# Second layer of a four-layer kernel: relative-bias rows and band gather 128 columns wide, GpSimd for the left parts, VectorE for the copies

## The diff under test

- The table for the bias rows has 128 columns instead of 256 (the left 128 columns were all the same). The eight products of a head have 128 columns each and fit in two fillings of the side bank instead of four.
- The copy of these rows out of PSUM goes from ScalarE (four of 128x512 a head) to VectorE (two of 128x512 a head), except for the first two heads.
- The store of the rows and the gather of the band move half as many columns. The skewed read of the bias stays 256 wide; it is issued at the end of the head's turn in the queue instead of the middle, one head earlier, into one of three bias buffers instead of two.
- GpSimd makes the left part of the bias (a 0/1 triangle times the first column of the rows, 128x1024) and adds it to the loaded bias (128x1024), for each head. VectorE's first add of a head waits for this instead of for the load.
- ScalarE's exponential of the left part reads the windows in SBUF instead of the gathered band, GpSimd masks it by the triangle (two of 128x512 a head), and VectorE's sum reads that. These steps come earlier in the order.

```diff
--- before.py
+++ after.py
@@ -265,7 +265,7 @@
     nc = c.nc
     ALL = HB * UT
     LAG = UT + 5
-    NQS, NKS, NB, NW, NP = 5, 4, 2, 3, 5
+    NQS, NKS, NB, NW, NP = 5, 4, 3, 3, 5
     FULL = STACK + NPART
     EDGE = BAND // 4
     FOUR = S // 4
@@ -278,9 +278,12 @@
         probsT = [c.sb(ctx, f"{tag}_probsT{j}", [P, S], F32)[:, :] for j in range(NP - 2)]
         probsT += [c.rolled[:, :, :].rearrange("p t d -> p (t d)"), c.xnT[:, :]]
         windows = [c.sb(ctx, f"{tag}_windows{j}", [P, UT, BAND], F32) for j in range(NW)]
-        bias_rows = [c.sb(ctx, f"{tag}_bias_rows{j}", [P, UT, BAND], F32) for j in range(2)]
+        bias_rows = [c.sb(ctx, f"{tag}_bias_rows{j}", [P, UT, P], F32) for j in range(2)]
         bias = [c.sb(ctx, f"{tag}_bias{j}", [P, UT, BAND], F32) for j in range(NB)]
-        band = c.sb(ctx, f"{tag}_band", [P, UT, BAND], F32)
+        band = c.sb(ctx, f"{tag}_band", [P, UT, P], F32)
+        ahead = [c.sb(ctx, f"{tag}_ahead{h}", [P, 4, P], F32) for h in range(2)]
+        below = c.sb(ctx, f"{tag}_below", [P, P], BF16)
+        first_bias = c.sb(ctx, f"{tag}_first_bias", [P, UT], F32)
         bandT = [c.sb(ctx, f"{tag}_bandT{j}", [P, 4, P], F32) for j in range(2)]
         left = [c.sb(ctx, f"{tag}_left{j}", [P, UT], F32) for j in range(3)]
         ident = c.sb(ctx, f"{tag}_ident", [P, P], BF16)
...
@@ -367,11 +374,11 @@
             return head if u == 0 and 0 <= head < HB else None
 
 
-        use_of = {("bias", x // 4, x % 4): x for x in range(8)}
+        use_of = {("bias", x // 2, x % 2): x for x in range(4)}
         step_chores = {}
         for n in STEPS:
-            for kind, x, offset in (("bias", 0, -2 * UT), ("bias", 1, 2 - 2 * UT), ("bias", 2, 3 - 2 * UT), ("bias", 3, 4 - 2 * UT),
-                                    ("max", 0, UT + 1), ("band", 0, UT + 6), ("band", 1, UT + 7), ("out", 0, OUT)):
+            for kind, x, offset in (("bias", 0, -2 * UT), ("bias", 1, 3 - 2 * UT), ("max", 0, UT + 1),
+                                    ("band", 0, UT + 6), ("band", 1, UT + 7), ("out", 0, OUT)):
                 head = head_at(n, offset)
                 if kind == "bias" and n < UT - 1:
                     head = 2 if x == n else None
@@ -399,9 +406,9 @@
                     sp.dma_start(k[j][0:STACK, :], key_stack(dram, head * DH)).then_inc(k_loaded[j], 16)
 
             def store_bias(head):
-                sp.wait_ge(side_freed, used("bias", head, 3))
-                j = (head - 2) % NB
-                after(sp, bias_loaded[j], 16 * ((head - 2) // NB + 1))
+                sp.wait_ge(side_freed, used("bias", head, 1))
+                if head >= 2:
+                    sp.wait_ge(bias_loaded[(head - 2) % NB], 16 * ((head - 2) // NB + 1))
                 sp.dma_start(rel["bias_rows"][head % 2], bias_rows[head % 2][:, :, :]).then_inc(bias_stored, 16)
 
             def skew_bias(head):
@@ -421,7 +428,6 @@
                 sp.wait_ge(windows_stored[head % NW], 32 * (head // NW + 1))
                 if head:
                     sp.wait_ge(side_freed, used("band", head - 1, 1))
-                after(sp, left_made, 2 * head)
                 sp.dma_start(band[:, :, :], rel["band_rows"][head % 2]).then_inc(band_loaded, 16)
 
             def place_max(head):
@@ -443,8 +449,6 @@
                 if head > 0:
                     place_max(head - 1)
                     gather_band(head - 1)
-                if 0 < head < HB - 1:
-                    skew_bias(head + 1)
                 if head < HB:
                     store_windows(head, 0)
                 if head + 3 < HB:
@@ -453,6 +457,8 @@
                     store_bias(head + 2)
                 if head < HB:
                     store_windows(head, 1)
+                if head + 2 < HB:
+                    skew_bias(head + 2)
 
         @block.gpsimd
         def _(pool):
@@ -476,6 +482,30 @@
                 nc.gpsimd.tensor_copy(v[head % 2][:, :, :, 0:DH], vh[:, :, head * UT * DH:(head + 1) * UT * DH]
                                       .rearrange("p m (t d) -> p m t d", t=UT)).then_inc(v_ready, 1)
 
+            def spread_bias(head):
+
+                rows = bias_rows[head % 2]
+                pool.wait_ge(bias_stored, 16 * (head + 1))
+                after(pool, bias_spread, 2 * head)
+                nc.gpsimd.tensor_copy(first_bias[:, :], rows[:, :, 0]).then_inc(bias_spread, 1)
+                pool.wait_ge(bias_spread, 2 * head + 1)
+                nc.gpsimd.tensor_tensor(rows[:, :, :], below[:, :].rearrange("p (z x) -> p z x", z=1).broadcast_to([P, UT, P]),
+                                        first_bias[:, :].rearrange("p (u z) -> p u z", z=1).broadcast_to([P, UT, P]), ALU.mult)                    .then_inc(bias_spread, 1)
+
+            def fill_bias(head):
+
+                j = head % NB
+                pool.wait_ge(bias_spread, 2 * (head + 1))
+                pool.wait_ge(bias_loaded[j], 16 * (head // NB + 1))
+                nc.gpsimd.tensor_tensor(bias[j][:, :, 0:P], bias[j][:, :, 0:P], bias_rows[head % 2][:, :, :], ALU.add)                    .then_inc(bias_filled, 1)
+
+            def mask_left(head, half):
+
+                pool.wait_ge(left_lit, 2 * head + half + 1)
+                nc.gpsimd.tensor_tensor(ahead[half][:, :, :], ahead[half][:, :, :],
+                                        below[:, :].rearrange("p (z x) -> p z x", z=1).broadcast_to([P, 4, P]), ALU.mult)\
+                    .then_inc(left_masked, 1)
+
             def finish(head):
                 over_u = recip[:, :].rearrange("p (u z) -> p u z", z=1).broadcast_to([P, UT, DH])
                 lefts = left[head % 3][:, :].rearrange("p (u z) -> p u z", z=1).broadcast_to([P, UT, DH])
@@ -497,6 +527,10 @@
                 nc.gpsimd.memset(windows[j][:, 0, 0:EDGE], NOWHERE).then_inc(edges_cleared, 1)
                 nc.gpsimd.memset(windows[j][:, UT - 1, BAND - EDGE:BAND], NOWHERE).then_inc(edges_cleared, 1)
             nc.gpsimd.memset(none[:, :], 0.0).then_inc(none_made, 1)
+            nc.gpsimd.memset(below[:, :], 1.0).then_inc(below_made, 1)
+            pool.wait_ge(below_made, 1)
+            nc.gpsimd.affine_select(out=below[:, :], in_=below[:, :], compare_op=ALU.is_gt, fill=0.0,
+                                    base=0, pattern=[[-1, P]], channel_multiplier=1).then_inc(below_made, 1)
             nc.gpsimd.tensor_copy(ident[:, :], c.ident[:, :]).then_inc(ident_made, 1)
             for j in range(2):
                 nc.gpsimd.memset(v[j][:, :, :, :], 0.0).then_inc(v_cleared, 1)
@@ -504,10 +538,21 @@
             for j in range(2):
                 nc.gpsimd.memset(v[j][:, :, :, DH:DH + 1], 1.0).then_inc(v_ones, 1)
             pool.wait_ge(none_made, 1)
+            pool.wait_ge(below_made, 2)
+            spread_bias(0)
+            spread_bias(1)
+            fill_bias(0)
             for head in range(HB + 2):
+                if head + 1 < HB:
+                    fill_bias(head + 1)
                 if head < HB:
+                    mask_left(head, 0)
                     split_max(head)
                     values(head)
+                if head + 2 < HB:
+                    spread_bias(head + 2)
+                if head < HB:
+                    mask_left(head, 1)
                 if head >= 2:
                     finish(head - 2)
             pool.wait_ge(head_done, HB)
@@ -600,9 +645,9 @@
             def bias_rows_of(head, x):
                 if x == 0:
                     pe.wait_ge(q_loaded[head % NQS], 16 * (head // NQS + 1))
-                for y in range(2):
-                    u = 2 * x + y
-                    last = nc.tensor.matmul(side_bank[:, y * BAND:(y + 1) * BAND], q[head % NQS][0:STACK, u * P:(u + 1) * P], rel["embk"],
+                for y in range(4):
+                    u = 4 * x + y
+                    last = nc.tensor.matmul(side_bank[:, y * P:(y + 1) * P], q[head % NQS][0:STACK, u * P:(u + 1) * P], rel["embk"],
                                             start=True, stop=True)
                 return last
 
@@ -610,7 +655,7 @@
                 if x == 0:
                     pe.wait_ge(band_loaded, 16 * (head + 1))
                 for y in range(4):
-                    last = nc.tensor.transpose(side_bank[:, y * P:(y + 1) * P], band[:, 4 * x + y, P:BAND], c.ident[:, :])
+                    last = nc.tensor.transpose(side_bank[:, y * P:(y + 1) * P], band[:, 4 * x + y, :], c.ident[:, :])
                 return last
 
             def chore(kind, head, x):
@@ -646,8 +691,8 @@
                 if t == 3:
                     last.then_inc(ffn_down, 1)
 
-            for x in range(8):
-                chore("bias", x // 4, x % 4)
+            for x in range(4):
+                chore("bias", x // 2, x % 2)
             for g in range(NC):
                 ffn_turn(g)
             for g in range(NC):
@@ -680,7 +725,7 @@
             def top(n, head, u):
                 if u == 0:
                     after(dve, max_split, 4 * (head - 1))
```

(73 more changed lines are left out.)

## What the kernel has to compute

```python
def _L1_attn_ref(x, mask, Wq, bq, Wk, bk, Wv, bv, Wo, bo, embK, embV):
    B, S, H, NH, MRP = (4, 128, 128, 16, 64)
    DK = H // NH

    def _rel_idx(seq_len):
        r = jnp.arange(seq_len)
        dist = r[None, :] - r[:, None]
        return jnp.clip(dist, -MRP, MRP) + MRP
    nb, seq_len, _ = x.shape
    idx = _rel_idx(seq_len)
    rk = embK[idx]
    rv = embV[idx]

    def proj(W, b):
        return (x @ W.T + b).reshape(nb, seq_len, NH, DK).transpose(0, 2, 1, 3)
    q = proj(Wq, bq)
    k = proj(Wk, bk)
    v = proj(Wv, bv)
    logits = jnp.einsum('bhqd,bhkd->bhqk', q, k) + jnp.einsum('bhqd,qkd->bhqk', q, rk)
    w = jax.nn.softmax(logits, axis=-1)
    out = jnp.einsum('bhqk,bhkd->bhqd', w, v) + jnp.einsum('bhqk,qkd->bhqd', w, rv)
    out = out.transpose(0, 2, 1, 3).reshape(nb, seq_len, NH * DK)
    return out @ Wo.T + bo
```

## Where the time went without the edit

| | |
|---|---|
| time, median of 3 runs | 917.96 us (913.21 to 967.01) |
| profiled execution, its span on the slowest core (core 6) | 915.2 us |
| spans of the 8 cores | 893.5 to 915.2 us |
| mean granted TensorE clock, core 6 | 0.927 |
| busy over the span: PE, DVE, ACT, POOL | 87%, 68%, 64%, 20% |
| 500 to 550 us (this phase): PE, DVE, ACT, POOL busy | 50.00, 40.58, 42.55, 5.83 us |
| the same 50 us: DMA engines' busy share, rate | 0.85, 245 GB/s |

### One profiled run, no edit

One profiled execution on the slowest core, in us unless ns is written; L12 is line 12 of the kernel. 1 busy time (PEld: TensorE's weight loads), 2 busy tenths in 40 slices (PEclk: granted clock), 3 DMA queues, 4 the chain that ended last, 5 costly groups with the idle time before them and its releaser, 6 DMA issues. The chain is left out here.

```text
span 915.2 us, 18706 instructions; the slowest of 8 cores (893.5 to 915.2 us)
## 1 busy us (share of the span) xinstructions
PE 799.7 (87%) x7013; PEld 471.0 (51%) x7013; DVE 621.7 (68%) x1083; ACT 583.8 (64%) x1143; POOL 180.5 (20%) x369
## 2 busy tenths in 40 slices
PE   4799999999984487998998999999939968999957
PEld 2453333333342145555665666666526746777745
DVE  4578778888536657677776888778145756888834
ACT  4657778777864355787886888878724644555422
POOL 1540000000000400000000110001001137788500
PEclk9899999999996578799998999999978989999959
DMA  3213334553001468687788788894201032222100
GB/s 77 73 53 94 117 98 138 177 157 93 27 1 66 145 198 216 193 218 218 214 251 259 215 256 232 230 260 132 70 1 33 17 90 60 62 62 55 29 1 6
DMA packets 117105, 112.06 MB, mean 122 GB/s; under 512 B 20617, under 2 KB 104633, under 8 KB 117017
## 3 DMA queue, kind: packets, MB, share of 16 engines
q1 hardware_dynamic: 112873, 109.58, 41.7%
q10 hardware_dynamic: 4144, 1.30, 0.7%
HBM read 64.56 MB, written 45.91 MB: 121 GB/s over the span
## 5 line engine op out<-in xcount | busy, mean ns | idle before, releaser
L1242 DVE TENSOR_REDUCE l_att_negmax<-psum 128x1 f32<-128x1024 f32 x128 | 156.7, 1225 | 46.3 <-PE psum L1150 46.0
L1298 ACT ACTIVATE l_att_probsT<-psum 128x512 f32<-128x512 f32 x256 | 148.7, 597 | 39.8 <-PE psum L1172 38.1
L690 DVE TENSOR_REDUCE l_att_negmax<-psum 128x1 f32<-128x1024 f32 x128 | 156.8, 1225 | 4.4
L688 DVE TENSOR_TENSOR psum<-psum,l_att_bias 128x256 f32<-128x256 f32 (+1 forms) x128 | 52.4, 409 | 82.7 <-PE psum L529 81.9
L762 ACT ACTIVATE l_att_probsT<-psum 128x512 f32<-128x512 f32 x156 | 93.2, 601 | 19.0 <-PE psum L550 15.1
L1172 PE MATMUL psum<-l_att_qb,l_att_kb 75*128 75x512 bf16 x256 | 97.5, 385 | 0.5 <-ACT l_att_probsT L1298 0.3
L1188 PE MATMUL psum<-l_att_probsT,l_att_v 128*32 128x256 f32 x1024 | 81.6, 391 | 0.3 <-issue 0.2
L1150 PE MATMUL psum<-l_att_ka,l_att_qa 72*128 72x512 bf16 x256 | 76.6, 380 | 0.6 <-ACT l_h L975 0.6
L2488 ACT ACTIVATE l_probs<-psum,l_negmax 128x1024 f32<-128x1024 f32 x32 | 35.6, 1113 | 58.8 <-DVE l_negmax L2367 58.8
L545 PE MATMUL psum<-ident,l_att_windows 128*128 128x128 f32 x352 | 68.7, 285 | 3.3 <-DMA l_att_q<-l_att_max_rows 1.8
L774 ACT ACTIVATE l_att_windows<-psum,l_att_negmax 128x256 f32<-128x256 f32 (+1 forms) x128 | 58.8, 460 | 11.3 <-DVE l_att_negmax L690 11.3
(11 more groups left out here) (402 smaller groups left out, 1582.6 us busy)
## 6 DMA issues: line engine op xcount, KB each, us to landing
l_bias_scratch<-l_att_bias_rows SPq DMA_DIRECT2D x16, 1024.0 KB, 11.4
l_att_bias<-l_bias_scratch SPq DMA_DIRECT2D x16, 1024.0 KB, 10.8
l_band_scratch<-l_att_windows SPq DMA_DIRECT2D x32, 512.0 KB, 6.7
l_att_band<-l_band_scratch SPq DMA_DIRECT2D x16, 1024.0 KB, 7.5
l_bias_scratch<-l_fill SPq DMA_DIRECT2D x8, 384.0 KB
l_band_scratch<-l_fill SPq DMA_DIRECT2D x8, 384.0 KB
l_att_qa<-l_q_dram SPq DMA_DIRECT2D x16, 144.0 KB
l_att_ka<-l_k_dram SPq DMA_DIRECT2D x16, 144.0 KB
```

What stands on the lines that cost most here:

```text
L690: nc.vector.tensor_reduce(negmax[head % 2][:, u:u + 1], flat, AX.X, ALU.max, negate=True).then_inc(maxed, 1)
L1242: nc.vector.tensor_reduce(negmax[j][:, u:u + 1], score_bank[s % 2].rearrange("p a n -> p (a n)"), AX.X, ALU.max, negate=True).then_inc(max ...
L1298: nc.scalar.activation(probsT[s % NP][:, h * CH:(h + 1) * CH], turned_bank[h], ACT.Exp).then_inc(probs_ready[h], 1)
```

## On the chip

Run time went up by 8.5%.

The changed kernel took 992.66 us (987.29 to 1018.77), the kernel before, run beside it, 914.35 us. The ratio is 1.0846, with a 95% interval of 1.078 to 1.0913: slower, by about 78 us. The prediction was 908 us.

The account below looks back on a forecast made before the run. TensorE's own work was taken to bound the second layer's attention. From 918 us, 7 came off for smaller matmuls and 4.5 for DMA waits, and 1.5 was added for VectorE's copies: about 908 us, range 897 to 923.

Parts of the forecast that it names:

- halving two of the large transfers relieves the queue: Second layer's attention: 4 to 5 us won of TensorE's 13.2 us of waits for the queries, band and maxima DMAs.
- the DMA engines are busy 0.88 of the time: Middle of the second layer's attention: DMA load read from the profile, beside a TensorE that never stops.
- TensorE's own work shrinks by 6.8 us: Bias-row products: 128 columns less save about 53 ns each, over 8 matmuls in 16 heads.
- VectorE's two copies hide: Second layer's attention: two 0.68 us copies a head, 22 us in all, mostly hidden, costing 1 to 2 us.
- GpSimd's fill ends in time: Next head's bias fill fits between one head's output and the next head's first add, with little to spare.
- the strongest way to be slower: GpSimd's in-order chain ends late; first adds of 14 heads wait 1.5 to 2 us, adding some 25 us: 933 us.
- The slower side: Whole kernel slower by over 2%, chance 0.09; within 2% had 0.76 and faster by over 2% had 0.15.

## Afterwards

### Why the prediction was wrong

The main cause of the measured outcome is one DMA in the wrong place of a queue. The change issues the 1 MB skewed read of the bias one turn earlier, ahead of the 6 KB of row maxima that TensorE needs to begin the next head's turned scores. These then released TensorE 8.1 to 12.2 us after their issue, where about 6 us were to spare (the time to the release less TensorE's wait), and TensorE waited 52.9 us in 13 heads. Around 11 of these waits its granted clock fell from 1.00 to 0.50 and stayed there for 6 us or more after TensorE's restart, which made its own work about 40 us longer. With this read put back behind the maxima, and all the rest of the change kept, the kernel took 907.76 us against 918.44 us before; with nothing but this move in the kernel before, it took 1015.48 us; and with half of the read ahead of the maxima and half behind them, it took 945.2 us.

Point by point:

- The prediction said: halving two of the large transfers relieves the queue; 4 to 5 us of TensorE's 13.2 us of DMA waits are won. This is the step that failed. It counted the bytes of the queue and left out their order, although the diff moves the read. The bytes did fall (112.06 to 95.28 MB for the core), and TensorE's waits for queries and band were gone, but the wait for the maxima went from 1.8 to 52.9 us. With the order put back the three waits came to 3.1 us, so there the relief was real, and about 10 us rather than 4 to 5; part of it was lost again at the start of the phase (below), and TensorE's idle time over the whole span fell by 4.2 us only (115.5 to 111.3 us).
- The prediction said: the DMA engines are busy 0.88 of the time. It was read as a load, and not as a warning: a small transfer that the bound engine waits for had about 6 us to land in, and the bias read put in front of it took that away. Where TensorE waited, it was released 6.4 to 7.0 us after the issue with none of the read in front, 7.3 to 9.5 us with 512 KB of it, and 8.1 to 12.2 us with the whole 1 MB.
- The prediction said: TensorE's own work shrinks by 6.8 us. The direction was right: in the kernel with the order put back its busy time was 795.8 us against 799.7 us, 3.9 us less, and a product of the bias rows took 220 ns instead of 279, 59 ns less against the 53 estimated. That the clock could take back six times as much was no term of the sum: the changed kernel's matmuls took 39.8 us more. With filler matmuls in the place of the wait, the granted clock held 1.00 from 455 us on and TensorE's other work was back at about 794 us. The Trainium skill, TensorE: Matmul & The Clock Gate, "What's actually happening", has it that the throttled state is the default and that activity releases it. By that rule an idle TensorE pays twice, and the filler run agrees.
- The prediction said: VectorE's two copies hide, at a cost of 1 to 2 us. They took 0.69 us each, and inside the phase they hid: VectorE was busy 17.64 of 20 us with the order put back, and TensorE waited less than 1 us at a time for them. At the start of the phase one did not: TensorE waited 8.2 us for the first copy (7.4 us in the changed kernel). All its waits for copies of bias rows came to 11.2 us with the order put back and to 6.5 us before, so the term was about 5 us and not 1 to 2.
- The prediction said: GpSimd's fill ends in time, with little to spare; the strongest way to be slower is that it does not. The fill was longer than assumed (2.36 us, not 1.9), and GpSimd's new work came to 6.6 us a head and not 5.7, yet only the very first add of the phase waited for it, by 15.7 us in the changed kernel; that is what held up the first copy. So this mechanism came once and not in 14 heads, and with the order put back the kernel was no slower for it. The slower side had been given a chance of 0.09, and the mechanism that made the loss was not among the rivals.

Once the one DMA had been moved the kernel took 907.76 us, and 908 us were forecast. That agreement is partly luck: between the two profiled executions TensorE's own work gave 3.9 us and not 6.8, its waits for the three DMAs 10.1 us and not 4 to 5, and its waits for the copies took back 4.7 us and not 1 to 2.

### What to carry to other kernels

Read a moved DMA as a change of its own: list the queue in order of issue before and after, and for each small transfer that the bounding engine waits for, set the bytes now in front of it against the time it has to land. Issue the small, urgent transfer first and the large one right behind it; if the order can't be had, a second queue gave back most of the loss here (922.83 us against 992.66). And where TensorE is the bound, count a repeated wait of 4 us at about twice its length, since the matmuls after it ran at a lower clock. Shorter waits cost less on top of themselves: with half of the bias read in front, 12 waits of 24.3 us in all came with 9.2 us of longer work.

### What the runs showed of the hardware

- Where TensorE waited for a 6 KB transfer, it was released 6.4 to 7.0 us after the issue with no bias read in front, 7.3 to 9.5 us with 512 KB and 8.1 to 12.2 us with 1 MB in the same queue, and 6.7 to 7.4 us (9.3 us once) with the 1 MB in another queue.
- TensorE's waits of 4 us on average (52.9 us in 13) took its mean granted clock in the phase to about 0.8 (a mean over stretches at 2.4 GHz, 1.00, and at 1.2 GHz, 0.50); the busy time of the same 7013 matmuls rose from 799.7 to 839.5 us. Keeping it at work held the clock at 1.00 from 455 to 640 us. The length of one wait alone did not decide it: a wait of 2.58 us left the clock at 1.00, and around one of 1.55 us it fell to 0.50, both with half of the bias read in front.
- GpSimd's 128x1024 float32 sum took 2.36 us with two full inputs, and its product of two broadcast ones (one of them bfloat16) 1.90 us, while VectorE's 1024-column maximum kept its duration (1224 or 1225 ns in every run).
